# Graph gathers on GpSimd: a loop over a ring of indices, or every gather written out

**Trace summary.** How to read it: one execution, slowest core, us unless ns; L and a number is a source line. 1 busy time by engine, 2 the same in 40 slices (tenths; PEclk the granted TensorE clock), 3 DMA queues, 4 the chain that set the end, 5 groups by cost and what they waited for, 6 DMA issues and landing times. The chain is left out here.

```text
span 3911.6 us, 78837 instructions
## 1 busy us (share of the span) xinstructions
PE 2957.1 (76%) x12353; PEld 2091.0 (53%) x12354; DVE 2534.9 (65%) x8807; ACT 1218.2 (31%) x4856; POOL 1878.1 (48%) x1962
## 2 busy tenths in 40 slices
PE   1990777776777776978788886588788488888999
PEld 0220443334333334446666665466666378887888
DVE  8997777776555555866777776677777644444332
ACT  1992444442111111112444443222222222222222
POOL 0000777772777771000777773177777247770000
PEclk9995999998887787989778887788888655558999
DMA  1001333333333332001333333133333300010000
GB/s 67 0 0 46 107 106 107 106 107 82 106 106 106 106 106 44 0 0 35 97 104 104 104 104 54 42 106 105 106 105 106 75 8 8 8 8 6 8 11 11
DMA packets 111674, 256.20 MB, mean 65 GB/s; under 512 B 36698, under 2 KB 55700, under 8 KB 110996
## 3 DMA queue, kind: packets, MB, share of 16 engines
q0 software_dynamic: 89088, 224.59, 22.8%
q1 hardware_dynamic: 22548, 31.20, 2.3%
HBM read 238.14 MB, written 17.52 MB: 65 GB/s over the span
## 5 line engine op out<-in xcount | busy, mean ns | idle before, releaser
L657 POOL DMA_INDIRECT g<-table_dram,idx x1664 | 1602.9, 963 | 1451.1 <-issue 637.3
L833 PE MATMUL sum<-g,oh 128*128 128x260 f32 (+1 forms) x3904 | 1350.6, 476 | 508.1 <-DMA g<-table_dram,idx 112.7
L833 PEld LDWEIGHTS sum<-g,oh 128*128 128x128 f32 x3904 | 819.3, 247 | 946.8 <-DVE acc L676 409.9
L676 DVE TENSOR_TENSOR acc<-acc,sum 128x260 f32 x1672 | 710.6, 425 | 428.4 <-PE sum L833 356.4
L667 DVE TENSOR_SCALAR oh<-iota,graph_place 128x128 f32<-128x128 f32 x1720 | 534.8, 314 | 10.6 <-PEq L1023 6.9
L798 PEld LDWEIGHTS look<-edm,ohT 128*128 128x128 f32 x2264 | 375.1, 241 | 87.0 <-issue 69.7
L798 PE MATMUL look<-edm,ohT 128*128 x2264 | 358.2, 285 | 49.7 <-issue 26.0
L777 ACT COPY idx<-graph_src 128x1 int32 x1664 | 246.2, 189 | 467.4 <-DMA g<-table_dram,idx 465.1
L657 POOL DMA_INDIRECT g<-router_dram,idx x288 | 272.9, 948 | 194.3 <-ACT idx L754 106.9
L707 DVE TENSOR_TENSOR e<-g,look 128x16 f32<-128x16 f32 (+1 forms) x280 | 46.9, 167 | 419.8 <-DMA g<-table_dram,idx 241.3
L748 ACT COPY ohT<-flip 128x512 f32<-128x512 f32 x286 | 166.7, 584 | 285.1 <-PE flip L789 284.9
(11 more groups left out here) (347 smaller groups left out, 3313.3 us busy)
## 6 DMA issues: line engine op xcount, KB each, us to landing
g<-table_dram,idx POOLq DMA_INDIRECT x1664, 2.8
table_dram<-table SPq DMA_DIRECT2D x52, 260.0 KB, 2.3
g<-router_dram,idx POOLq DMA_INDIRECT x288, 2.3
w<-in_w SPq DMA_DIRECT2D x2, 2048.0 KB, 9.6
x<-in_x SPq DMA_DIRECT2D x1, 3328.0 KB, 13.4
out_x<-x SPq DMA_DIRECT2D x13, 256.0 KB, 2.0
rows<-in_rows SPq DMA_DIRECT2D x1, 2124.0 KB, 17.1
sw<-in_sage SPq DMA_DIRECT2D x2, 512.0 KB
```

What stands on the lines that cost most here:

```text
L657: nc.gpsimd.indirect_dma_start(out=g[:, u, :], out_offset=None, in_=table, in_offset=bass.IndirectOffsetOnAxis(ap=idx[:, u:u + 1], axis=0) ...
L676: nv.tensor_tensor(at, at, total[:, u, 0:W], ALU.add).then_inc(c.added.sem, 1)
L833: nc.tensor.matmul(total[:, u % 4, 0:W], oh[:, u, :], g[:, u, :], start=True, stop=True).then_inc(c.summed.sem, 1)
```

**Timings so far.**

| what | us |
|---|---|
| median of 3 runs (range) | 3909.16 (3907.42 to 3912.97) |
| the profiled execution's span | 3911.6 |
| GpSimd, gathers of 260-wide rows: 1664, mean 963 ns | 1602.9 busy, 1451.1 idle before |
| GpSimd, gathers of the last layer: 288, mean 948 ns | 272.9 busy, 194.3 idle before |
| ScalarE, copies of an index: 1664, mean 189 ns | 246.2 busy |

**Task.**

```python
# 50000 edges (src, dst sorted); router: 32768 other edges over 2048 slots + self loops
x = x + sage(layernorm(x), src, dst)     # two aggregations: segment_sum(h[src], dst)
x = x + slice_attention(layernorm(x))    # dense
x = x + gat(layernorm(x), src, dst)      # two aggregations: segment_sum(h[src] * alpha, dst)
x = x + experts(layernorm(x), src, dst)  # one aggregation of 16-wide rows by a softmax
                                         # over the same kind of edges, then 4 gelu MLPs

def segment_sum(src, seg, n):
    return jax.ops.segment_sum(src, seg, n)
```

**Modification.** The loop on GpSimd becomes straight code: one gather for every chunk, its index read from its own column of `slots.src`, its wait on a constant. The ring `idx`, its copies on ScalarE with their waits, and their semaphore go. The other engines keep their loops.

```diff
         @block.gpsimd
         def _(pool):
-            freed = pool.alloc_register(f"freed{n}")
-            pool.reg_mov(freed, summed_at + 1 - RING)
-            with pool.Fori(0, turns) as i:
-                for u in range(RING):
-
-                    pool.wait_ge(c.indexed.sem, index_at + i * RING + (u + 1))
-                    pool.wait_ge(c.summed.sem, freed)
-                    pool.reg_add(freed, freed, 1)
-                    nc.gpsimd.indirect_dma_start(
-                        out=g[:, u, :], out_offset=None, in_=table,
-                        in_offset=bass.IndirectOffsetOnAxis(ap=idx[:, u:u + 1], axis=0)).then_inc(c.gathered[u], 16)
+            for k in range(chunks):
+                if k >= RING:
+                    pool.wait_ge(c.summed.sem, summed_at + k + 1 - RING)
+                nc.gpsimd.indirect_dma_start(
+                    out=g[:, k % RING, :], out_offset=None, in_=table,
+                    in_offset=bass.IndirectOffsetOnAxis(ap=slots.src[:, k:k + 1], axis=0)).then_inc(c.gathered[k % RING], 16)
...
         def _(act):
...
-            for u in range(RING):
-                nc.scalar.copy(idx[:, u:u + 1], slots.src[:, u:u + 1]).then_inc(c.indexed.sem, 1)
...
                     for u in range(QUAD * q, QUAD * q + QUAD):
-                        act.wait_ge(c.gathered[u], gathered_at + i * 16 + 16)
-                        nc.scalar.copy(idx[:, u:u + 1], slots.src[:, bass.ds(i * RING + (u + RING), 1)]).then_inc(c.indexed.sem, 1)
                         side_step(side and side.scalar_step, act, i, u)
```

More of the change, by code:

```diff
@@ L618, in gather_sum @@
     opening = QUAD if heads else 0
-    index_at, gathered_at, onehot_at = c.indexed.base, c.gather_base, c.onehots.base
+    gathered_at, onehot_at = c.gather_base, c.onehots.base
     summed_at, added_at, ready_at, weighted_at = c.summed.base + opening, c.added.base + opening, c.ready.base, c.weighted.base
@@ L623, in gather_sum @@
         nc.sbuf_tensor(f"g{n}", [P, RING, W], F32) as g, nc.sbuf_tensor(f"oh{n}", [P, RING, P], F32) as oh,
-        nc.sbuf_tensor(f"idx{n}", [P, RING], I32) as idx, nc.sbuf_tensor(f"ohT{n}", [P, 2, QUAD, P], F32) as oht,
+        nc.sbuf_tensor(f"ohT{n}", [P, 2, QUAD, P], F32) as oht,
         nc.sbuf_tensor(f"e{n}", [P, QUADS, QUAD, HEADS], F32) as e, nc.sbuf_tensor(f"e2{n}", [P, QUADS, QUAD, HEADS], F32) as e2,
@@ L842, in gather_sum @@
     c.gather_base += 16 * turns
-    c.indexed.base += chunks + RING
     c.onehots.base += chunks + RING - opening
@@ L1895, in __init__ @@
         self.taken = count("taken")
-        self.indexed = count("indexed")
         self.summed = count("summed")
```

**Effect.** The edit hardly moved the run time (-0.2%).

The kernel after takes 3905.28 us (median of 20 runs, 3901.05 to 3907.63); the kernel before, beside it, 3912.54 us (20 runs, 3907.42 to 3915.02). The ratio is 0.998, its 95% interval 0.9973 to 0.9986: 5 to 11 us less. The profiled execution after has a span of 3900.0 us, against 3911.6.

The account below looks back on a forecast made before the run. GpSimd's gathers, 1.25 us apart, were taken to set the pace and stay unchanged; some 4 us saved at the starts of five stages gave 3909 - 4 = 3905 us, range 3875 to 3918.

Parts of the forecast that it names:

- The pace stays at 1.25 us a gather: GpSimd's gathers in the aggregations: 1952 gathers keep 1.25 us, 0.94 us of record and 0.30 us of gap.
- a fixed part of handing over an indirect transfer: Between two gathers on GpSimd: the 0.30 us gap is a fixed hand-over cost, not sequencer work the change removes.
- The rival of some 400 us back: Gaps between gathers are register and wait work, 594 us in 1948 gaps; about 3500 us; faster had chance 0.30.
- the rival of straight code that stalls on loading: GpSimd's straight code: loading it stalls and makes the kernel slower; no size given, chance 0.15.
- the loop's turn leaves no mark: GpSimd's second aggregation: gap reads 0.30 us in forty gathers in a row, across at least two loop turns.
- The long records of 1.15 to 1.18 us put down to VectorE: A few gather records in the second aggregation: VectorE lengthens them, since the first has the same loop, mean 0.947 us.
- About 4 us won at the starts of the five stages: First gather of each of five stages: waits on ScalarE disappear, some 4 us in all, 3909 - 4 = 3905.
- in five stages the first gather no longer waits for a ScalarE copy (0.19 us and its signal): Start of each stage on GpSimd: the copy wait of 0.19 us and its signal goes, part of some 4 us.
- three side steps: First stage's first gather: it also no longer waits for three side steps, part of the some 4 us; no separate size.

**Why the prediction was right, and where its reason was not.**

**The pace stays at 1.25 us a gather: right.** The forecast took the 0.30 us between two gathers for a fixed part of handing over an indirect transfer, and not for the waits, register operations and branches that the change removes. It had VectorE, TensorE and ScalarE with slack, and GpSimd as the engine that sets the pace. After the change a gather is a single instruction, and the gap is 0.30 us still (322.6 us over 1059 gaps, 270.5 over 888); four of five aggregations last within 0.4 us of what they did, 519.69 and 519.82 us the first. The main cause of the small outcome is this: the removed work was hidden. GpSimd's sequencer, the part that reads instructions, waits and counts, runs ahead of the gather that is being made. With twelve increments of an unused semaphore put ahead of each gather of the loop, 0.94 us in all by their own slope, the gap grew by only 0.35 us; the loop's own work comes to 0.66 us a gather by that slope, and to 0.68 us by the sequencer's records in the kernel before; with the 0.44 us of a turn it is 1.10 us, still under the 1.25 that GpSimd needs anyway. The Trainium skill (Advanced Engine Details and Errata, Sequencer Loop) describes a sequencer that pushes an engine instruction into a queue, where it waits for its semaphores. The trace agrees: the sequencer's records for the gathers to come are 0.68 us apart at the start of a stage, while the gathers follow each other 1.25 us or more apart, and 0.59 us of the twelve increments were hidden. What the gap of 0.30 us itself consists of, no run shows; it isn't the work that was removed. The rival of some 400 us back, by which the gap was register and wait work, is refuted by the unchanged gap (there are 1947 such gaps within the stages; the forecast counted 1948, which changes nothing). So is the rival of straight code that stalls on loading: the page counts 37 packets of instructions on queue q14 against 26, but the longest gap within a stage is 0.3 us.

**The argument for it, that the loop's turn leaves no mark: right, and now the turn is seen.** With the twelve increments, which make the sequencer the slower of the two, a turn costs 0.44 us more than a gather within it; before, it cost none. What doesn't show in a gap can still be work, as long as it has a shadow to lie in.

**The long records of 1.15 to 1.18 us put down to VectorE: the traces bear it out.** They are there after the change too, where no loop turns, at 1214.79 and 1235.06 us; VectorE had begun its 0.42 us addition of `x` and the table 0.05 us before. Both gathers ended 0.8 us after that addition did. The longest gathers keep the same distance: beside a VectorE operation of 7.09 us one took 7.70 us before the change and 6.76 after, and each ended 0.8 us after that operation. No run changed VectorE's work.

**About 4 us won at the starts of the five stages, 3905 us: the place was right, the size and the reason missed, and the closeness of the total is luck.** The forecast took 4 us from 3909, a median of three runs; the kernel before takes 3912.54 us over 20 runs, and the gain is 7.3 us (5 to 11). So the base was 3.4 us too low and the gain 3.3 us too small, and the two errors cancel. The step that failed is that "in five stages the first gather no longer waits for a ScalarE copy (0.19 us and its signal), and in the first for three side steps". That wait was worth 1.75 us in the first stage and nothing in the others: with the copies and their waits put back in straight code, the first gather came 2.52 us after VectorE's first operation in the first stage, against 0.77 without them, and 0.63 us after it in the fifth, as without them. The larger part was entering the loop ahead of the first gather, a term the forecast didn't have: 5.42 - 2.52 = 2.90 us in the first stage and 0.35 to 0.37 in each of the others. The kernel with only its first 16 gathers written out and its loop, its register waits and its later copies kept took 3907.72 us against 3914.05, as much as the whole change within the intervals; with the copies put back into the straight code it took 3908.64. Over the five stages the first gathers come 9.36 us behind VectorE's first operations before the change and 3.27 after: 6.1 us less, where the times give 5 to 11.

The third of a microsecond is the sequencer's work on entry: in the second aggregation the records of the loop's three register instructions and two waits run from 966.6 to 966.9 us. Why the first entry costs 2.90 us stays open. Its sequencer passed the wait for the copy at 383.9 us, as that copy ended, and came to the next one it has a record of only at 386.8, with nothing but the first gather between; in the second aggregation this step took 0.6 us. So it stood at the gather itself. A load of code is a candidate: the DMA view of the kernel before, from 384.6 to 385.6 us, has one packet, and it is of instructions.

```profile
DMA packets 1, 0.01 MB, mean 8 GB/s; under 512 B 0, under 2 KB 0, under 8 KB 0
...
q14 instruction: 1, 0.01, 2.4%
```

But the packet doesn't name its engine, and the kernel after has one too between 382.8 and 387 us, where no gap between gathers is longer than 0.30 us:

```profile
q14 instruction: 1, 0.01, 0.5%
```

Nor is it a jump into the loop that is paid for: the loop's branches come only at the ends of its turns, the first of them at 397.0 us, ten microseconds after the first gather began.

```profile
L651 POOLq COMPARE_BRANCH  x122: 40/45/58, 397.0 to 3514.6; - x122
```

With the twelve increments put in, eleven of them ran between the wait and the first gather, from 385.1 to 385.9 us (one shares the wait's record), and the instruction behind that gather still came 3.0 us after the wait had passed, at 387.6. What the first gather of the loop waited for, no run shows.

**The profiled execution is 11.6 us shorter, more than the starts explain.** About 2.8 us lie in the batch norm ahead of the fourth aggregation, which the change doesn't touch. TensorE's windows there (us, busy, granted clock, DMA share and GB/s) and its timeline, before:

```profile
2437.00:2444.00 7.00, 6.45 (x17) 0.55 0.01 2
...
2437.55 13.45 PE L1234 MATMUL bnsum<-table,ones 128*128 128x256 f32 x48 [3.34 <-ACT table L1218]
```

and after:

```profile
2432.00:2439.00 7.00, 6.35 (x29) 1.00 0.01 2
...
2432.65 10.63 PE L1224 MATMUL bnsum<-table,ones 128*128 128x256 f32 x48 [3.34 <-ACT table L1208]
```

After the same 3.34 us of idling, the clock is at 0.55 of its full 2.4 GHz in one, so mostly at the lower level of 1.2 GHz, and at 1.00 in the other: 13.45 against 10.63 us. Another 0.94 us is the one gather of 7.70 us before and 6.76 after, at the start of the fourth aggregation: it began 0.22 us into VectorE's operation before, and 1.15 us into it after. Some 1.8 us of the 11.6 are left without a name, and whether the clock falls as it did in every execution wasn't tried; the 6.1 us of the starts lie within the interval of the times without either.

**What to carry to other kernels.**

Before taking instructions off an engine, ask whether its sequencer has spare time under the work it issues: a gap that is the same at the turn of a loop as within it isn't made of loop work, though such work may lie hidden under it. Where a producer paces the kernel with a fixed cost for each transfer, cheaper waits and addresses buy nothing; fewer transfers would be the thing to look at. What straight code won here was at the start of a stage, some 7 us of 3900, and the first 16 transfers written out ahead of the loop got it within the noise, with the loop kept.

**What the runs showed of the hardware that was not expected.**

- Entering a loop on GpSimd delayed its first gather by 2.90 us the first time and by 0.35 to 0.37 us each of the four later times; in the first, the sequencer stood at the gather until 2.9 us after its last wait had passed.
- An increment of a semaphore from GpSimd costs about 0.078 us of its sequencer, about 0.59 us of such work a gather were free, and the turn of the loop cost 0.44 us once it showed.
- With a loop body of 16 gathers with 40 increments each, the page counts 920 packets and 7.54 MB of instructions, against 26 and 0.21 MB.
- A gather that began 0.05 us after VectorE's 0.42 us addition of `x` and the table did took 1.18 us in place of 0.95, and one that began 0.22 us into an operation of 7.09 us took 7.70: each ended 0.8 us after VectorE's operation.
